# A two-layer graph kernel on eight cores: own quad second and native in each block, beta added in the ring by VectorE, loads by whole quads

**Trace summary.** One profiled execution on the slowest core, in us unless ns is written; L12 is line 12 of the kernel. 1 busy time (PEld: TensorE's weight loads), 2 busy tenths in 40 slices (PEclk: granted clock), 3 DMA queues, 4 the chain that ended last, 5 costly groups with the idle time before them and its releaser, 6 DMA issues.

```text
span 309.8 us, 3863 instructions; the slowest of 8 cores (304.4 to 309.8 us)
## 1 busy us (share of the span) xinstructions
PE 292.0 (94%) x1183; PEld 200.5 (65%) x1183; DVE 251.3 (81%) x374; ACT 186.7 (60%) x279; POOL 233.3 (75%) x163
## 2 busy tenths in 40 slices
PE   7798999789999999999999999999999999999991
PEld 7343455556777658866887668765876578866541
DVE  1576987999799995999699967999799958994734
ACT  4275433754577635966498636766598646944641
POOL 3365773696987598978999999969999999950302
PEclk9979999979999999999999999999999999999998
DMA  6999999969699779999999979999999979940000
GB/s 149 374 248 375 327 344 347 311 168 308 207 292 310 243 199 264 174 357 305 218 324 274 294 262 208 296 317 351 254 181 353 316 200 290 330 196 0 0 0 34
DMA packets 18597, 77.46 MB, mean 250 GB/s; under 512 B 2193, under 2 KB 2449, under 8 KB 15378
## 3 DMA queue, kind: packets, MB, share of 16 engines
q1 hardware_dynamic: 16992, 71.97, 74.9%
q10 hardware_dynamic: 1586, 5.26, 7.2%
HBM read 76.96 MB, written 0.26 MB: 249 GB/s over the span
## 4 chain that ended last, share of the span: by engine, by line
PE 47%; DMA 21%; POOL 18%; DVE 6%; SPq 3%; issue 2%; ACT 2%; POOLq 0%; DVEq 0%; ACTq 0%
DMA adj<-in_adj_t 14%; POOL tile_lo L1060 14%; PE agg_ps L439 8%; DMA x<-in_x 7%; PE agg_ps L426 7%; PE gate_agg_ps L530 7%; PE agg_ps L422 6%; PE agg_ps L423 6%; DVE deg_ps L868 3%; PE scr L485 1%; PE logit_ps L422 1%; ACT tile_hi L667 1%; PE scr L473 1%; PE logit_ps L426 1%; PE logit_ps L423 1%
## 5 line engine op out<-in xcount | busy, mean ns | idle before, releaser
L1060 POOL TENSOR_TENSOR tile_lo<-adj,tile_hi 128x1024 fp32r<-128x1024 f32 x69 | 177.4, 2600 | 25.3 <-ACT tile_hi L667 25.1
L868 DVE TENSOR_TENSOR deg_ps<-deg_ps,adj 128x1024 f32<-128x1024 f32 x112 | 137.4, 1227 | 9.2 <-DMA adj<-in_adj_t 2.1
L667 ACT ACTIVATE tile_hi<-adj 128x1024 fp32r<-128x1024 f32 x89 | 92.6, 1054 | 42.0 <-DMA adj<-in_adj_t 22.4
L422 PE MATMUL agg_ps<-tile_hi,h_hi 128*128 128x512 f32 x178 | 74.9, 421 | 0.0
L426 PE MATMUL agg_ps<-tile_lo,h_hi 128*128 128x512 f32 x178 | 70.4, 396 | 4.4 <-POOL tile_lo L1060 4.3
L439 PE MATMUL agg_ps<-adj,msg 128*128 128x512 f32 x148 | 70.3, 617 | 3.8 <-ACT msg L653 2.6
L423 PE MATMUL agg_ps<-tile_hi,h_lo 128*128 128x512 f32 x178 | 69.5, 390 | 0.0
L439 PEld LDWEIGHTS agg_ps<-adj,msg 128*128 128x128 f32 x148 | 28.1, 196 | 35.5 <-issue 31.8
L426 PEld LDWEIGHTS agg_ps<-tile_lo,h_hi 128*128 128x128 f32 x178 | 33.4, 188 | 14.4 <-POOL tile_lo L1060 7.6
L423 PEld LDWEIGHTS agg_ps<-tile_hi,h_lo 128*128 128x128 f32 x178 | 33.5, 188 | 8.7 <-issue 2.4
L422 PEld LDWEIGHTS agg_ps<-tile_hi,h_hi 128*128 128x128 f32 x178 | 33.5, 188 | 8.2 <-issue 2.2
(11 more groups left out here) (123 smaller groups left out, 362.9 us busy)
## 6 DMA issues: line engine op xcount, KB each, us to landing
adj<-in_adj_t SPq DMA_DIRECT2D x80, 512.0 KB, 12.3
adj<-in_adj_t SPq DMA_DIRECT2D x25, 1024.0 KB, 11.0
gate_adj<-in_adj_t ACTq DMA_DIRECT2D x10, 512.0 KB, 10.2
x<-in_x SPq DMA_DIRECT2D x8, 256.0 KB, 11.6
gate_adj<-in_adj_t SPq DMA_DIRECT2D x2, 512.0 KB, 7.8
w_sb<-in_weights SPq DMA_DIRECT2D x1, 384.0 KB, 16.1
out<-node_a SPq DMA_DIRECT2D x2, 128.0 KB, 1.7
cols_sb<-in_cols ACTq DMA_DIRECT2D x1, 16.5 KB, 3.3
```

Of the source, the lines that this page charges most:

```text
L422: pe.matmul(dst, w_hi, m_hi, start=start, stop=False)
L667: act.activation(tile_hi[:, tile_slot(unit), :, :], adj_unit(b, k), ACT.Copy).then_inc(hi_ready, 1)
L868: dve.tensor_tensor(deg_ps[:, :, :], deg_ps[:, :, :], here, ALU.add).then_inc(deg_added, 1)
L1060: pool.tensor_tensor(tile_lo[:, s, :, :], adj_unit(b, k), tile_hi[:, s, :, :].bitcast(F32), ALU.subtract).then_inc(lo_pool_ready, 1)
```

**Timings so far.**

| what | value |
| --- | --- |
| three runs | 311.14, 312.76, 312.63 us, median 312.63 |
| profiled execution: own time / span of slowest core | 312.05 / 309.8 us |
| spans of the 8 cores | 304.4 to 309.8 us |
| granted TensorE clock, by core | 0.98 to 0.99 |
| PE busy | 292.0 us (94%), 1183 instructions |
| DVE (VectorE) busy | 251.3 us (81%), 374 instructions |
| POOL (GpSimd) busy | 233.3 us (75%), 163 instructions |
| ACT (ScalarE) busy | 186.7 us (60%), 279 instructions |
| DMA | 77.46 MB, mean 250 GB/s |
| chain that ended last | PE 47%, DMA 21%, POOL 18%, DVE 6%, ACT 2% |

**Task.**

```python
h = relu(layernorm(x))
inv_deg = 1.0 / (sum(adj, axis=1) + beta)
x = x + (inv_deg[:, None] * (adj @ h + beta[:, None] * h) @ kernel + bias)
h = relu(layernorm(x))
messages = h @ W_msg + b_msg
q, k = messages @ W_q, messages @ W_k
probs = sigmoid(q @ k.T / sqrt(128) + gate_bias)
aggregated = (probs * adj * adj) @ messages
updated = relu(concat([h, aggregated], axis=1) @ W_upd + b_upd)
x = x + layernorm(updated) * ln_gamma + ln_beta
```

**Patch.** Within block `b` the quads are taken in a turned order, so that the block's own quad comes at place 1 (units 2 and 3), which are native. VectorE adds the diagonal into that quad in the ring, ahead of the degree sums and of TensorE; the small matmuls remain for block 0 only. The epsilon and the negated mean of a block's layer norm are computed by ScalarE at unit 9 rather than by GpSimd, whose part moves from unit 7 to 8. GpSimd adds all eight biases in block 1. All loads of `adj` are whole quads, and `x` comes in five loads, the second ahead of the kept quad.

```diff
-NATIVE = {b: (14, 15) for b in range(BLOCKS)}
+NATIVE = {}
 NATIVE[0] = tuple(range(UNITS))
 NATIVE[1] = (0, 1, 2, 3, 6, 9, 14, 15)
-NATIVE[2] = (4, 8, 12, 14, 15)
-LO_ON_VECTOR_GATED = (3, 7, 11)
+NATIVE[2] = (2, 3, 8, 11, 13)
+for _b in range(3, BLOCKS):
+    NATIVE[_b] = (2, 3)
+LO_ON_VECTOR_GATED = (6, 9, 12)
+OWN_PLACE = 1
+DIAGONAL_AHEAD = 1
-X_AFTER_QUAD = {0: (1, 2), 1: (3,), 2: (4,), 3: (5,), 4: (6,), 5: (7,)}
-WEIGHTS_AFTER_QUAD = 7
+X_LOADS = ((0,), (1,), (2, 3), (4, 5), (6, 7))
+X_LOAD_AFTER_QUAD = {0: 2, 2: 3, 4: 4}
+WEIGHTS_AFTER_QUAD = 8
-WHOLE_QUADS_UNTIL = 3
-POOL_RSTD = 7
-POOL_BIAS = 3
+POOL_RSTD = 8
+ACT_VARIANCE = 9
+POOL_BIAS = (0, 1, 2, 3, 6, 9, 14, 15)
-ACT_DIAGONAL = 8
+ACT_FIRST_DIAGONAL, ACT_DIAGONAL = 8, 1
+def source_quad(b, q):
+    return (q + b - OWN_PLACE) % QUADS if b else q
+def chunk_at(b, k, i):
+    return source_quad(b, k // 2) * QUAD + k % 2 * PAIR + i
...
 # SyncE
             load_x(0)
+            load_x(1)
             for pr in range(2):
                 sp.dma_start(gate_pair(0, pr), ...)
             for d in range(BLOCKS * QUADS):
                 b, q = d // QUADS, d % QUADS
-                if whole(b):
-                    if d:
-                        load_quad(b, q, adj_t[b, q])
-                else:
-                    for pr in range(2):
-                        load_unit(b, 2 * q + pr, adj_t[b, q][:, pr * PAIR:(pr + 1) * PAIR, :])
-                for g in X_AFTER_QUAD.get(d, ()):
-                    load_x(g)
+                if d:
+                    load_quad(b, q, adj_t[b, source_quad(b, q)])
+                if d in X_LOAD_AFTER_QUAD:
+                    load_x(X_LOAD_AFTER_QUAD[d])
...
 # TensorE
-                    c = k * PAIR + i
-                    start, stop = False, c == CHUNKS - 1
+                    c = chunk_at(b, k, i)
+                    start, stop = b > 0 and k == 0 and i == 0, k == UNITS - 1 and i == PAIR - 1
                     if native(b, k):
                         if i == 0:
                             adj_ready(pe, b, k)
+                            if own_pair(b, k):
+                                pe.wait_ge(diagonal_added, diagonals_added(b, k))
...
-                    if k == 0:
-                        add_diagonal(b)
+                    if k == 0 and b == 0:
+                        first_diagonal()
+                    if k == 0 and b >= 2:
+                        pe.wait_ge(msg_ready, b - 1)
...
 # ScalarE
+            def variance(e):
+                act.wait_ge(stats_ready, LN_FIRST + e + 1)
+                act.activation(LN_BLOCK[2], LN_BLOCK[1][:, :, 1], ACT.Identity, bias=epsilon[:, 0:1])...
+                act.activation(LN_BLOCK[4], LN_BLOCK[1][:, :, 0], ACT.Copy, scale=-1.0)...
...
-                    if k == ACT_DIAGONAL and b < LAST:
-                        set_diagonal(b + 1)
+                    if b == 0 and k == ACT_FIRST_DIAGONAL:
+                        set_diagonal(1)
+                    if b > 1 and k == ACT_DIAGONAL:
+                        set_diagonal(b)
...
 # VectorE
+            def add_diagonal(b, k):
+                adj_ready(dve, b, k)
+                dve.wait_ge(diagonal_ready, b + 1)
+                half = k % 2
+                own = adj_unit(b, k).rearrange("p i w -> p (i w)")
+                here = bass.AP(tensor=own.tensor, offset=own.offset + half * PAIR * P,
+                               ap=[own.ap[0], [W + P, PAIR], [1, P]])
+                dve.tensor_tensor(here, here, diagonal[:, half * PAIR:(half + 1) * PAIR, :],
+                                  ALU.add).then_inc(diagonal_added, 1)
...
-                dve.tensor_tensor(inv_deg[:, :], sums, cols_sb[:, e * QUAD:(e + 1) * QUAD],
-                                  ALU.add).then_inc(degrees_summed, 1)
-                dve.wait_ge(degrees_summed, e + 1)
+                if e == 0:
+                    (the same addition, for block 0 alone)
...
+                    if own_pair(b, k + DIAGONAL_AHEAD):
+                        add_diagonal(b, k + DIAGONAL_AHEAD)
...
 # GpSimd
-                    if k == POOL_BIAS:
-                        add_bias(b)
+                    if b == 1 and k in POOL_BIAS:
+                        add_bias(POOL_BIAS.index(k))
                     if b > 0 and k == POOL_RSTD:
-                        normaliser(LN_FIRST + b - 1, LN_BLOCK)
+                        block_normaliser(b - 1)
```

More of the change, by code:

```diff
@@ L159, in gnn_kernel @@
         ones = sb("ones", [P, 1])
+        epsilon = sb("epsilon", [P, 1])
         ones_row = sb("ones_row", [1, P])
@@ L183, in gnn_kernel @@
         scr = pb("scr", [P, W])
-        x_landed = [sem(f"x_landed{g}") for g in range(GROUPS)]
+        x_landed = [sem(f"x_landed{n}") for n in range(len(X_LOADS))]
         w_landed = sem("w_landed")
@@ L199, in gnn_kernel @@
         eps_added = sem("eps_added")
+        block_eps_added = sem("block_eps_added")
+        block_mean_negated = sem("block_mean_negated")
         mean_negated = sem("mean_negated")
@@ L211, in gnn_kernel @@
         diagonal_used = sem("diagonal_used")
+        diagonal_added = sem("diagonal_added")
         degrees_summed = sem("degrees_summed")
@@ L271, in place_of @@
             return b * UNITS + k - PAIR
-        def whole(b):
-            return b < WHOLE_QUADS_UNTIL or b == BLOCKS
         landed_count = {}
@@ L279, in gnn_kernel @@
             for k in range(0 if b else PAIR, UNITS if b < BLOCKS else PAIR * (BLOCKS - IN_STREAM)):
-                first = k - k % PAIR if whole(b) else k
+                first = k - k % PAIR
                 ring_place = place_of(b, first) % RING
@@ L284, in gnn_kernel, with own_pair, diagonals_added @@
                 landed_count[b, k] = ring_place, 16 * arrivals[ring_place]
+        def own_pair(b, k):
+            return b > 0 and k // 2 == OWN_PLACE
+        def diagonals_added(b, k):
+            return PAIR * (b - 1) + k % 2 + 1
         def adj_unit(b, k):
@@ L351, in group_of, with x_load_of @@
             return max(g for g in range(GROUPS) if GROUP_START[g] <= c)
+        def x_load_of(g):
+            return min(n for n, groups in enumerate(X_LOADS) if g in groups)
         def group_cols(ap, g):
@@ L383, in load_quad, with load_x @@
                     adj_landed[first], 16)
[L385 to L391, removed]
+            def load_x(n):
+                first = GROUP_START[X_LOADS[n][0]]
+                end = GROUP_START[X_LOADS[n][-1]] + GROUP_SIZE[X_LOADS[n][-1]]
+                sp.dma_start(x1[:, first:end, :], x[:, first:end, :]).then_inc(x_landed[n], 16)
             load_x(0)
+            load_x(1)
             for pr in range(2):
@@ L448, in neighbour_sums, with first_diagonal @@
                 mm.then_inc(native_used if native(b, k) else split_used, 1)
[L450 to L455, removed]
+            def first_diagonal():
+                pe.wait_ge(diagonal_ready, 1)
+                pe.wait_ge(h_ready, 1)
                 for a in range(QUAD):
-                    mm = pe.matmul(sub(agg_ps[:, b % 2, :], a), msg[:, b * QUAD + a, :], diagonal[:, a, :], start=a == 0,
-                                   stop=False)
+                    mm = pe.matmul(sub(agg_ps[:, 0, :], a), msg[:, a, :], diagonal[:, a, :], start=a == 0, stop=False)
                 mm.then_inc(diagonal_used, 1)
@@ L582, in epilogue @@
                     query()
-            pe.wait_ge(consts_ready, 3)
+            pe.wait_ge(consts_ready, 4)
             pe.wait_ge(ident_ready, 1)
@@ L669, in set_diagonal @@
             def set_diagonal(b):
-                if b:
-                    act.wait_ge(diagonal_used, b)
+                if b == 1:
+                    act.wait_ge(diagonal_used, 1)
+                if b > 1:
+                    act.wait_ge(diagonal_added, PAIR * (b - 1))
                 for a in range(QUAD):
@@ L686, in copy_sums @@
                 act.activation(agg_sb[:, :], agg_ps[:, e % 2, :], ACT.Copy).then_inc(sums_copied, 1)
+            def variance(e):
+                act.wait_ge(consts_ready, 4)
+                act.wait_ge(stats_ready, LN_FIRST + e + 1)
+                act.activation(LN_BLOCK[2], LN_BLOCK[1][:, :, 1], ACT.Identity, bias=epsilon[:, 0:1]).then_inc(
+                    block_eps_added, 1)
+                act.activation(LN_BLOCK[4], LN_BLOCK[1][:, :, 0], ACT.Copy, scale=-1.0).then_inc(block_mean_negated, 1)
             def relu(e):
@@ L715, in message_out @@
                     act.wait_ge(h_lo_ready, GROUPS)
-                act.wait_ge(native_used, max(n for n, (b, k) in enumerate(NATIVES) if k // 2 == e) + 1)
+                act.wait_ge(native_used, max(n for n, (b, k) in enumerate(NATIVES) if source_quad(b, k // 2) == e) + 1)
                 act.activation(nodes(msg, e), by_chunk(agg_ps[:, e % 2, :]), ACT.Copy).then_inc(msg_ready, 1)
@@ L744, in epilogue @@
                     copy_sums(e)
+                if k == ACT_VARIANCE:
+                    variance(e)
                 if k == ACT_RELU:
@@ L837, in _ @@
```

(35 more changed lines are left out.)

**Outcome.** Change in run time: +2.0%.

The changed kernel takes 318.78 us (median of 10 runs, 317.4 to 320.07) against 312.37 us (311.14 to 314.5). The ratio is 1.0202, with a 95% interval of 1.0175 to 1.0229: slower by 6.4 us. Its profiled execution took 318.45 us; its core spans are 311.1 to 316.4 us.

What follows compares the result with a forecast made beforehand. TensorE was taken to set the pace in blocks 1 to 7, GpSimd close behind. From 312.6 us, less 6.2 (diagonal products), 2.5 (block 1) and 0.5 (start), plus 2 (additions and later loads), came 305.4 us, range 300 to 311.

Steps and rivals of the forecast that it cites:

- Seven diagonal products off TensorE, 6.2 us: Blocks 1 to 7: seven of eight diagonal products leave TensorE, each 0.89 us on the chain of waits, 6.2 us less.
- GpSimd won't hold TensorE at the shorter pace: Blocks 2 to 7: GpSimd loses a 1.25 us bias addition and two operations of 0.2 to 1.1 us per block.
- Block 1 and the start, 3 us together: Block 1: 2.5 us back from a GpSimd wait and slow matmuls after it; start: at most 0.5 us from earlier x.
- Two additions of 0.35 us in a block, 2 us in all with their wait for the diagonal and the later loads: VectorE: additions of 0.7 us a block, perhaps 1 us waiting for ScalarE; with later loads and GpSimd start, 2 us added.
- 1.81 us of slack in VectorE's block: VectorE sat idle for 1.81 us before the residual, in a block where the additions would take 0.7 us.
- The strongest way to the other side: VectorE stalled behind ScalarE's diagonal, quad loads late: 10.5 us over seven blocks instead of 2, 313.9 us; slower overall given 0.08.
- the slow matmuls after a wait: Block 1: four native records after TensorE's 2.83 us wait took 3.3 instead of 1.7 us; part of the 2.5 us gain.

**Why the prediction was wrong.**

The forecast was 305.4 us, faster; the measured time is 318.78 us, slower by 2.0%. The main cause is the work added to VectorE: fourteen additions of the diagonal into the ring. With them left out, and ScalarE's building of their diagonals with them, all else as changed, the kernel took 305.17 us (ratio 0.980 to the kernel before). With the diagonal as TensorE matmuls again, still built by ScalarE, it took 309.16 us (0.992). The additions cost about 12.5 us where taking the matmuls away was to bring 6.2.

- *Seven diagonal products off TensorE, 6.2 us.* Right in size as work: a block that TensorE fills went from 33.15 to 32.30 us. As time it was too high. The full 0.85 us came in one block on four of the eight cores; elsewhere the good blocks took 33.0 to 33.7 us. Even with no addition at all, most blocks took 33.0 to 33.1 us instead of 33.2 to 33.3, since TensorE then waited 3.2 us in five waits for VectorE's gates. Between the two runs without additions, the seven products made 309.16 - 305.17 = 4.0 us on the slowest core and 1.9 us in the mean span of the cores.
- *GpSimd won't hold TensorE at the shorter pace.* Right: on the slowest core TensorE waited 1.2 us for it, 4.3 before.
- *Block 1 and the start, 3 us together.* The 2.83 us wait for GpSimd went, but a wait of 1.83 us for VectorE's subtraction came in its place. The start was 2.0 us shorter, block 1 1.6 us longer (medians over the cores). So 0.4 us came by then, not 3.
- *Two additions of 0.35 us in a block, 2 us in all with their wait for the diagonal and the later loads.* This is the step that failed: the term was 2 us and measured about 12.5. The additions took 12.0 us on average over the cores, 0.86 us each, and the subtractions of VectorE grew from 37.1 to 41.9 us; VectorE's busy time rose from 254.3 to 268.8 us. The length of 0.35 us came from the 1.21 us of a 128x1024 operation whose second input is in PSUM, scaled down; the data is a quarter (128x256), not half as the forecast put it. With both inputs in SBUF the small addition took 0.41 us when GpSimd was idle; begun under a GpSimd subtraction it stood still until that had ended, and took up to 1.96 us on the slowest core. With the second input read from PSUM, all fourteen took 0.40 to 0.42 us on that run's slowest core, and the kernel's ratio to the kernel before was 1.0057 instead of 1.0202. So about a third of the cost (0.0145 of 0.040 in the ratio, by the intervals a quarter to a half) is this standstill. The rest was not split further: it is what the additions cost at 0.41 us each, with the waits around them, on an engine for which TensorE waits.
- *1.81 us of slack in VectorE's block.* It was the slack of one block of the slowest core, where five waits gave 14.7 us, 2.9 us each; on the other cores the five gave 8.3 to 10.9 us, 1.7 to 2.2 us each. And it was measured against the old pace. A shorter TensorE block would eat 0.9 us of it, the additions 1.7, their wait for the diagonal 0.6, the longer subtractions 0.7: 3.9 us, more than all of it on any core.
- *The strongest way to the other side, 313.9 us: VectorE held up by the wait for ScalarE's diagonal, ring places freed late, loads late.* The right engine, but not the way: with loads of single units put back, the kernel took 317.9 us (ratio 1.0205), and with the diagonal built early, so that nothing waits for ScalarE, 318.18 us (1.0211). VectorE held up TensorE directly, by its subtractions (5.3 us) and its gates (7.5 us). Moving VectorE's first subtraction ahead of its residual left 318.9 us (1.017).
- *What the sum had on one side only.* It counted the slow matmuls after a wait as a gain in block 1, but no new ones. In block 4 TensorE waited for VectorE for 2.4 and about 1.0 us on every core. Three cores kept the full clock and took 36.3 us for it, against 32.3 for a block without waits; on the other five some 3 us at the 1.2 GHz level followed, and they took 37.8 to 37.9 us. So the clock cost about 1.5 us more there, on the slowest core in three blocks of the seven.

Why the bad blocks come every second time is not settled. VectorE's busy time on the slowest core was 28.9 and 31.0 us in two good blocks and 35.2 to 37.6 us in the bad ones, so it may fall behind in one block and catch up in the next; this was not tried.

**What to carry to other kernels.**

Before work is moved off the pacing engine, count the slack of the engine that gets it over all stages, on every core and at the new, shorter pace; here work of 6.2 us taken from one cost 12.5 us of time on the other. Take the price of the moved operation from a row with the same kinds of operands: two SBUF inputs on VectorE while GpSimd works in SBUF is another price than one input in PSUM (0.41 to 1.96 us against 0.40 to 0.42 here). Where TensorE waits for the second engine, each wait can cost clock as well, here 1.5 us on top of a wait of 2.41 us.

**What was not expected of the hardware.**

- Removing a wait in front of a VectorE operation with two SBUF inputs can lengthen the operation: with ScalarE's diagonal built early, waits of 3.6 us went (mean of the cores), and the additions took 1.2 us more in sum. On the slowest cores of the two profiles, which are not the same core, their mean went from 863 to 1108 ns.
- A VectorE addition with two SBUF inputs that begins under a GpSimd subtraction stands still until this one ends, also when GpSimd's next follows at once. Of the 52 additions over 0.6 us on the eight cores, all ended 0.28 or 0.29 us after the end of a subtraction, and 16 of them while the next one was already running. In the changed kernel an addition of VectorE, from 79.07 to 81.03 us, ended while GpSimd was in the second of three subtractions, the first of which ran until about 80.8 us (78.36 + a third of 7.22). VectorE:

```profile
79.07 1.96 DVE L896 TENSOR_TENSOR adj<-adj,diagonal 128x256 f32<-128x256 f32 x1
```

  GpSimd in the same stretch:

```profile
78.36 7.22 POOL L1123 TENSOR_TENSOR tile_lo<-adj,tile_hi 128x1024 fp32r<-128x1024 f32 x3 [0.95 <-ACT tile_hi L687]
```

- The first addition of a block's degrees (128x1024, both inputs in SBUF) took 1.22 us four times on the slowest core and 3.4 us the other three, each time with a GpSimd subtraction running when it began.
- The same TensorE wait was not always followed by the lower clock. In one block all eight cores had a wait of 2.40 or 2.41 us with one of 0.97 to 1.05 us some 4 us before it; on five the granted clock then fell to its 1.2 GHz level for some 3 us, on three it stayed at full.
